# Choosing experts for two sequences at once, with dummy products in the first steps and six shared units ahead of the routed ones

## What was changed

Sequences 0 and 1, and 2 and 3, are each chosen in one pass over four tiles instead of two passes over two. The choices fall in steps 3, 5 and 6 (before: one in each of the steps 2 to 6); sequences 5 to 7 are still chosen behind the steps. In steps 1, 2 and 4 the split of the expert weights moves ahead of the rotation. The second set of row numbers comes from a table of its own, filled once, and ScalarE copies it; GpSimd's addition for each sequence is gone. GpSimd places rows one step later, and those of sequences 3 and 4 both in step 6; the first of sequence 5's four transfers goes ahead of the last norm. The low part of the biases moves from VectorE to GpSimd. TensorE gets 8 more dummy products in step -1, 9 in step 0 and 6 in step 1. Of the 8 shared units, 6 now come ahead of the routed ones and 2 behind.

```diff
-NS0 = 4
+NS0 = 6
+PAIRS = (0, 2)
...
             def choose_first(b):
-                n = NSEL * b
-                dS = dall[:, 2 * b:2 * b + 2, :]
-                dve.wait_ge(s_lg, b + 1)
-                v.tensor_tensor(lg[:, :, :], Rb[:, 0:2 * NE].rearrange("p (j e) -> p j e", j=2),
-                                rb.rearrange("p (o e) -> p o e", o=1).broadcast_to([P, 2, NE]), ALU.add).then_inc(s_sel, 1)
+                n, w = sel_base(b), tiles(b)
+                dS = dall[:, 2 * b:2 * b + w, :]
+                dve.wait_ge(s_lg, b + w // 2)
+                c0 = 2 * (b % 2)
+                v.tensor_tensor(lg[:, 0:w, :], Rb[:, c0 * NE:(c0 + w) * NE].rearrange("p (j e) -> p j e", j=w),
+                                rb.rearrange("p (o e) -> p o e", o=1).broadcast_to([P, w, NE]), ALU.add).then_inc(s_sel, 1)
...
# GpSimd
-            def route_rows(b):
-
-                if b == 0:
+            def route_rows(b, part=(0, 1, 2, 3)):
+                if b == 0 and part[0] == 0:
                     pool.wait_ge(s_fill, 16 * (NROW // (P * FILL)))
-                pool.wait_ge(s_rows, 2 * b + 2)
-                r1 = rows[:, b % 4, 1, :, P:RW]
-                gp.tensor_tensor(r1, r1, ones[:, 0:2 * (RW - P)].rearrange("p (j f) -> p j f", j=2),
-                                 ALU.add).then_inc(s_row1, 1)
-                pool.wait_ge(s_row1, b + 1)
-                pool.wait_ge(s_pos, NPOS * (b + 1))
-                for c in range(2):
-                    for j in range(2):
-                        gp.indirect_dma_start(
...
+                pool.wait_ge(s_rows, 3 * b + 3)
+                pool.wait_ge(s_pos, NPOS * rank_calls(b))
+                for q in part:
+                    gp.indirect_dma_start(
...
             def step(k):
                 if live(k, 2):
-                    if k > 1:
-                        pool.wait_ge(s_sel, NSEL * (k - 1))
+                    if chooses(k) is not None:
+                        pool.wait_ge(s_sel, sel_base(chooses(k) + 2))
                     distances(k + 2)
                     spots(k + 2)
+                if live(k, -2):
+                    low_part(k - 2)
...
-                if live(k, -2):
+                if live(k, -3):
+                    route_rows(k - 3)
+                if k == NSEQ - 2:
                     route_rows(k - 2)
-                if live(k, -1):
-                    low_part(k - 1)
...
             steps(step)
+            low_part(NSEQ - 3)
             ln_rows(NSEQ - 2)
             rms_rows(NSEQ - 1)
+            route_rows(NSEQ - 3, (0,))
             ln_rows(NSEQ - 1)
-            route_rows(NSEQ - 3)
+            route_rows(NSEQ - 3, (1, 2, 3))
             route_rows(NSEQ - 2)
             route_rows(NSEQ - 1)
...
# ScalarE
-                for c in range(2):
-                    ac.copy(rows[:, b % 4, c, :, :], hid[:, 2 * b:2 * b + 2, :]).then_inc(s_rows, 1)
+                ac.copy(rows[:, b % 4, 0, :, :], hid[:, 2 * b:2 * b + 2, :]).then_inc(s_rows, 1)
+                ac.copy(rows[:, b % 4, 1, :, 0:P], hid[:, 2 * b:2 * b + 2, 0:P]).then_inc(s_rows, 1)
+                ac.copy(rows[:, b % 4, 1, :, P:RW], second_id[:, 2 * b:2 * b + 2, :]).then_inc(s_rows, 1)
...
# VectorE
-                if live(k, -2):
-                    choose_first(k - 2)
-                    choose_second(k - 2)
+                if k in (1, 2, 4):
+                    split_low(k + 1)
+                if chooses(k) is not None:
+                    choose_first(chooses(k))
+                    choose_second(chooses(k))
...
-                if live(k, 0) and k > 0:
+                if k in (3, 5, 6):
                     split_low(k + 1)
-                if live(k, -2):
-                    positions(k - 2)
+                if chooses(k) is not None:
+                    positions(chooses(k))
...
-            bias_low()
             steps(step)
             weigh(NSEQ - 1)
             residual(NSEQ - 2)
             statistics(NSEQ - 2)
+            choose_first(NSEQ - 3)
             gated(NSEQ - 1)
-            choose_first(NSEQ - 3)
...
# TensorE
-                    keep_warm(1, 4)
+                    keep_warm(1, 12)
...
-                if live(k, -2):
-                    rank(k - 2)
+                if chooses(k) is not None:
+                    rank(chooses(k))
                 if live(k, 0):
                     sum_squares(k)
-                if live(k, -2):
+                if live(k, -1):
                     pe.wait_ge(s_x1p, 2 * k)
-                    if k == 2:
-                        pe.wait_ge(s_cst, 17)
                     hold_clock(7, 6)
...
+                if k == 0:
+                    pe.wait_ge(s_cst, 17)
+                    hold_clock(1, 9)
...
-            add_routed(0)
-            carry(6)
-            add_routed(1)
-            carry(7)
-            for c in range(2, NCH):
+            for c in range(NCH - 2):
                 add_routed(c)
+                if c > 2 and c < 5:
+                    carry(c + 3)
+            add_routed(NCH - 2)
+            add_routed(NCH - 1)
...
+def tiles(b):
+
+    return 4 if b in PAIRS else 2
...
+def chooses(k):
+
+    return {3: 0, 5: 2, 6: 4}.get(k)
```

More of the change, by code:

```diff
@@ L79, in build @@
         half = sb("half", [P, 4])
+        second_id = sb("second_id", [P, NT, RW - P])
         epsr = sb("epsr", [P, 2])
@@ L132, in build @@
         x1l = sb("x1l", [P, T], F16)
[L134 to L139, removed]
+        lg = sb("lg", [P, 4, NE])
+        d2 = sb("d2", [P, 4, NE])
+        q1 = sb("q1", [P, 4, NE])
+        q2 = sb("q2", [P, 4, NE])
+        q3 = sb("q3", [P, 4, NE])
+        o12 = sb("o12", [P, 2, 4, NE])
         chosen = sb("chosen", [P, NT, NE])
-        rr = sb("rr", [P, 4, 2])
-        im8 = sb("im8", [P, 2, NE])
+        rr = sb("rr", [P, 4, 4])
+        im8 = sb("im8", [P, 4, NE])
         below = sb("below", [P, P])
@@ L145, in build @@
         part0 = sb("part0", [P, NE])
-        pq = sb("pq", [P, 2, 2, NE])
-        pf = sb("pf", [P, 4])
+        pq = sb("pq", [P, 2, 4, NE])
+        pf = sb("pf", [P, 2, 4])
         posu = sb("posu", [P, 4, 4], U32)
@@ L280, in build @@
         s_b2 = sem("s_b2")
+        s_b2w = sem("s_b2w")
         s_one = sem("s_one")
@@ L284, in build @@
         s_rows = sem("s_rows")
-        s_row1 = sem("s_row1")
+        s_sid = sem("s_sid")
         s_sel = sem("s_sel")
@@ L448, in _ @@
                     allow_small_or_imprecise_dtypes=True).then_inc(s_cst, 1)
+            gp.iota(second_id[:, :, :], pattern=[[2 * P, NT], [0, RW - P]], base=1, channel_multiplier=2,
+                    allow_small_or_imprecise_dtypes=True).then_inc(s_sid, 1)
             gp.memset(one16[:, :], 0.0).then_inc(s_one, 1)
@@ L468, in _ @@
                                  base=32 * q, pattern=[[1, 32]], channel_multiplier=-1).then_inc(s_eye, 1)
+            pool.wait_ge(s_eye, 5)
+            pool.wait_ge(s_b2, 1)
+            gp.tensor_scalar(b2a[32:33, :, :], b2a[32:33, :, :], WS, None, ALU.mult).then_inc(s_b2w, 1)
+            pool.wait_ge(s_b2w, 1)
+            gp.tensor_tensor(b2p[32:33, :, :], b2a[32:33, :, :], b2h[32:33, :, :], ALU.subtract).then_inc(s_b2w, 1)
+            pool.wait_ge(s_b2w, 2)
             pool.wait_ge(s_dt, 1)
@@ L517, in low_part @@
                 gp.tensor_tensor(x1l[:, bass.ts(b, L)], x1Tb[:, b % 2, :], x1h[:, bass.ts(b, L)], ALU.subtract).then_inc(s_x1l, 1)
-            def route_rows(b):
-                if b == 0:
+            def route_rows(b, part=(0, 1, 2, 3)):
+                if b == 0 and part[0] == 0:
                     pool.wait_ge(s_fill, 16 * (NROW // (P * FILL)))
-                pool.wait_ge(s_rows, 2 * b + 2)
-                r1 = rows[:, b % 4, 1, :, P:RW]
-                gp.tensor_tensor(r1, r1, ones[:, 0:2 * (RW - P)].rearrange("p (j f) -> p j f", j=2),
-                                 ALU.add).then_inc(s_row1, 1)
-                pool.wait_ge(s_row1, b + 1)
-                pool.wait_ge(s_pos, NPOS * (b + 1))
-                for c in range(2):
-                    for j in range(2):
-                        gp.indirect_dma_start(
-                            out=xg, out_offset=bass.IndirectOffsetOnAxis(ap=posu[:, b % 4, 2 * c + j:2 * c + j + 1], axis=0),
-                            in_=rows[:, b % 4, c, j, :], in_offset=None).then_inc(s_xg[b % 4], 16)
+                pool.wait_ge(s_rows, 3 * b + 3)
+                pool.wait_ge(s_pos, NPOS * rank_calls(b))
+                for q in part:
+                    gp.indirect_dma_start(
+                        out=xg, out_offset=bass.IndirectOffsetOnAxis(ap=posu[:, b % 4, q:q + 1], axis=0),
+                        in_=rows[:, b % 4, q // 2, q % 2, :], in_offset=None).then_inc(s_xg[b % 4], 16)
             def step(k):
                 if live(k, 2):
-                    if k > 1:
-                        pool.wait_ge(s_sel, NSEL * (k - 1))
+                    if chooses(k) is not None:
+                        pool.wait_ge(s_sel, sel_base(chooses(k) + 2))
```

(94 more changed lines are left out.)

17 lines of the change are left out of this document (6 added, 11 removed).

## The computation

```python
x = hidden                                        # (8, 256, 128)
x = layernorm(x + ssm(x))                         # projections, rope, scan, gate, rms, W_out
h_shared = gelu(x @ shared_w1 + shared_b1) @ shared_w2 + shared_b2
routing = softmax(x @ router_w + router_b)        # 8 experts
sel_w, sel_idx = top_k(routing, 2)
sel_w = sel_w / (sum(sel_w) + 1e-9)
for e in range(8):                                # each 128 -> 512 -> 128
    y = gelu(x @ exp_w1[e] + exp_b1[e]) @ exp_w2[e] + exp_b2[e]
    residual += combine[:, e:e+1] * y             # combine holds sel_w at sel_idx
x = layernorm(x + h_shared + residual)
```

## Where the time went without the edit

| what | before |
|---|---|
| median of 3 runs | 282.28 us |
| profiled execution: time, span | 279.46 us, 277.7 us |
| TensorE (PE) busy | 238.7 us, 86% |
| VectorE (DVE) busy | 211.5 us, 76% |
| ScalarE (ACT) busy | 172.4 us, 62% |
| GpSimd (POOL) busy | 159.7 us, 57% |
| mean granted TensorE clock | 0.949 |

### One profiled run, no edit

One profiled execution on the slowest core, in us unless ns is written; L12 is line 12 of the kernel. 1 busy time (PEld: TensorE's weight loads), 2 busy tenths in 40 slices (PEclk: granted clock), 3 DMA queues, 4 the chain that ended last, 5 costly groups with the idle time before them and its releaser, 6 DMA issues.

```text
span 277.7 us, 6981 instructions
## 1 busy us (share of the span) xinstructions
PE 238.7 (86%) x2209; PEld 191.3 (69%) x2209; DVE 211.5 (76%) x553; ACT 172.4 (62%) x439; POOL 159.7 (57%) x213
## 2 busy tenths in 40 slices
PE   8998696879997787879988739999999999999970
PEld 3876355557665665646645638888888888899970
DVE  1149989586999999999777998777778777778470
ACT  2578286964564747466253924677888888874071
POOL 8266457252679788785757710166665655674180
PEclk9999979895999999989999959999999999999996
DMA  7746999842120403030101111122222223101831
GB/s 221 277 180 208 270 409 382 339 154 78 49 68 0 116 2 106 10 107 10 43 11 49 51 49 42 41 81 67 70 72 67 71 79 83 56 14 32 270 97 57
DMA packets 22165, 30.46 MB, mean 110 GB/s; under 512 B 3088, under 2 KB 17111, under 8 KB 22132
## 3 DMA queue, kind: packets, MB, share of 16 engines
q1 hardware_dynamic: 18928, 25.04, 27.5%
q0 software_dynamic: 2496, 4.27, 4.7%
q10 hardware_dynamic: 708, 0.72, 0.8%
HBM read 15.88 MB, written 15.04 MB: 111 GB/s over the span
## 4 chain that ended last, share of the span: by engine, by line
PE 36%; POOL 9%; issue 4%; DVE 4%; DMA 2%; ACT 1%; SPq 0%; POOLq 0%; ACTq 0%; DVEq 0%
PE ps L1436 7%; PE ps L1435 5%; POOL routed_rows L531 5%; PE ps L1437 5%; PE ps L1379 4%; PE ps L1381 4%; PE ps L1380 4%; PE ps L1396 2%; PE ps L1430 2%; PE ps L1494 1%; POOL frs L583 1%; DMA routed_rows<-rows,posu 1%; DMA cum<-routed_rows 1%; POOL rstd L513 1%; PE ps L1501 0%
## 5 line engine op out<-in xcount | busy, mean ns | idle before, releaser
L557 POOL DMA_INDIRECT routed_results<-cum,idall x46 | 48.1, 1045 | 44.7 <-ACT cum L752 36.7
L1436 PE MATMUL ps<-w2p,U 128*128 (+1 forms) x248 | 49.2, 224 | 0.1
L1435 PE MATMUL ps<-w2p,V 128*128 (+1 forms) x248 | 49.0, 224 | 0.0
L1437 PE MATMUL ps<-w2p,U 128*128 (+1 forms) x248 | 48.6, 222 | 0.0
L1036 DVE TENSOR_TENSOR V<-dt,U 128x512 f16<-128x512 f32 x62 | 42.9, 692 | 2.1
L1034 DVE CAST U<-dt 128x512 f16<-128x512 f32 x62 | 28.6, 461 | 19.1 <-PE ps L1437 15.3
L531 POOL DMA_INDIRECT routed_rows<-rows,posu x32 | 31.9, 998 | 9.7 <-issue 7.3
L744 ACT ACTIVATE dt<-ps,bcur 128x256 f32<-128x256 f32 x92 | 36.1, 483 | 0.0
L1436 PEld LDWEIGHTS ps<-w2p,U 128*128 128x128 f16 x248 | 24.5, 99 | 3.0 <-issue 0.5
L1435 PEld LDWEIGHTS ps<-w2p,V 128*128 128x128 f16 x248 | 24.5, 99 | 1.4
L1379 PE MATMUL ps<-xh,sc 128*128 128x256 f16 x92 | 25.1, 273 | 0.2 <-ACT dt L744 0.2
(11 more groups left out here) (232 smaller groups left out, 657.4 us busy)
## 6 DMA issues: line engine op xcount, KB each, us to landing
routed_rows<-filler SPq DMA_DIRECT2D x13, 660.0 KB, 8.2
cum<-routed_rows SPq DMA_DIRECT2D x23, 132.0 KB
w1r<-in_w SPq DMA_DIRECT2D x9, 256.0 KB, 2.7
w2r<-in_w SPq DMA_DIRECT2D x9, 256.0 KB, 3.1
cum<-cum_rows SPq DMA_DIRECT2D x4, 512.0 KB, 7.9
dt<-cum_rows SPq DMA_DIRECT2D x4, 512.0 KB, 4.9
hid<-in_hidden SPq DMA_DIRECT2D x4, 256.0 KB, 5.5
cosT<-routed_results SPq DMA_DIRECT2D x4, 256.0 KB, 3.8
```

The source lines that it names most:

```text
L557: gp.indirect_dma_start(out=yk, out_offset=bass.IndirectOffsetOnAxis(ap=idall[:, r, s:s + 1], axis=0), in_=yr[:, r % 4, s, :], in_offset=None,
L1435: te.matmul(to, gl[:, par, c0:c0 + P], w2e[:, f, 0, :], start=False, stop=False)
L1436: te.matmul(to, gh[:, par, c0:c0 + P], w2e[:, f, 1, :], start=False, stop=False)
L1437: m = te.matmul(to, gh[:, par, c0:c0 + P], w2e[:, f, 0, :], start=False, stop=(f == FC - 1))
```

## On the chip

Slower: a run takes 2.5% more time than it did.

| kernel | median | lowest to highest | ratio to before, 95% |
|---|---|---|---|
| before | 282.72 us (4 runs) | 280.8 to 283.9 | 1 |
| after | 289.62 us (4 runs) | 287.77 to 291.52 | 1.025 [1.016, 1.034] |

The change makes the kernel 6.9 us slower at the median, 2.5%. Medians are over all executions; ratios leave out those that fell into a slower state, so the two can differ by some tenths of a per cent. Positions are therefore compared as distances from a mark inside each trace, and sizes of effects are taken from medians. The mark is the last weighting of scores: VectorE's product of scores and decays (`Pm`) for the last sequence.

What follows compares the result with a forecast made beforehand. VectorE was taken as busiest in the steps, TensorE close behind. Gains of 1.5 us from the steps and 6.5 us from the wait, less 1.5 us at the end, made 6.5 us: 275.8 us, range 269.5 to 280.5.

Steps and rivals of the forecast that it cites:

- The four added transfers delay the last norms, so the rows land only about 2 us earlier, and the first shared unit starts where it did.: GpSimd's last step: eight transfers there, twelve behind, 1.27 us each; routed rows about 2 us earlier, first shared unit unmoved.
- 4.5 us earlier in the steps: Sequence steps: two lose their choice, 1.5 to 2 us each, plus about 1.5 us from clock; last step 4.5 us earlier.
- The estimate of 13 us of TensorE work in a step: Steps without a choice: TensorE's own work of some 13 us sets the pace, so VectorE's saving passes on only partly.
- Dummy products lift the slow clock of the early stretch: TensorE, early stretch: added dummy products should lift the 0.55 clock, worth about 1.5 us.
- 6.5 us from two more shared units over the wait for rows: TensorE before the first routed rows: two more shared units cover the 5.9 us wait and slow clock behind, about 6.5 us.
- 1.5 us of wait at the end: Kernel's end: two units fewer ahead of the sums, so about 1.5 us of wait for loads of routed results appears.
- The rival: Last norms and tail: delayed norms and exposed tail cost 9 us together, more than the wait gives; 285 us, slower 0.06.

Runs made afterwards that it cites:

- the four variants of the changed kernel: Kernel after with last norms ahead of moved transfers (281.67 us), bias work back on VectorE (290.69 us), both (281.88 us), or sequence 5's first transfer moved back (290.37 us).

## Afterwards

### Why the prediction was wrong

The forecast was 275.8 us, 6.5 us faster; measured were 289.6 us, 6.9 us slower (before 282.7 us).

**Main cause.** GpSimd works through its queue in order. The change puts eight indirect transfers in its last step where four had been, and right behind them stands the norm of sequence 6, a small operation that the whole end of routing hangs on. Each transfer takes 1.27 us from start to start, so four more are worth 5.1 us; measured from the last weighting of scores (VectorE's last product of scores and decays), the norm was used 4.6 us later, at 10.45 instead of 5.87 us. VectorE waits 5.7 us for it; the rest of the choice of sequence 5 stands behind that norm in VectorE's program; TensorE stands still for 5.0 us until it gets that choice. Behind the standstill TensorE's granted clock is at 0.59 over 9 us, and the work queued on it in order (rankings, turns, and dummy products, whose results nobody uses) takes up to 1.9 times as long: six dummies 2.72 us instead of 1.46 us. That adds 3.2 us, 2.1 of them on ten dummy products. The end of routing, from the last weighting to the first shared unit, so grows by 7.7 us, from 18.5 to 26.3 us. With the change kept but the norms ahead of the moved transfers the kernel took 281.7 us and this stretch 18.7 us; with only the new order put into the kernel before, it took 290.0 us and 28.7 us. So the order is both needed and enough for the loss of 7 to 9 us. Its weight lies on the four transfers ahead of the norm of sequence 6: with only the one transfer ahead of sequence 7's norm moved back, the kernel stayed at 290.4 us.

The Trainium skill, "Perfetto Trace Analysis", section "Tensor Engine Instruction (MATMUL, LD_WEIGHTS)", says that the queues of ScalarE, VectorE and GpSimd are strictly first in, first out. The trace agrees: the norm's inputs were ready at 137.50 us and it ran at 143.97 us, behind the transfers and one split of 0.68 us that stood ahead of it.

Point by point:

- **"The four added transfers delay the last norms, so the rows land only about 2 us earlier, and the first shared unit starts where it did."** This is the step that failed and turned a gain into a loss. The delay of the norms was seen, and the eight and twelve transfers were counted rightly, but the delay was charged to the routed rows alone. The norms also release the choice, and through it TensorE's rankings and the last turns of x, which the first shared unit waits for. Forecast for the start of the first unit: no delay. Measured against the last weighting: 7.7 us later, of which 4.6 us stand already at TensorE's ranking of sequence 5, from the four transfers, and 3.2 us, as the trace reads, are work on TensorE at the slow clock. The rows were not 2 us earlier but later: the last transfer ended 34.2 us behind the last weighting, against 26.8 us in before.
- **4.5 us earlier in the steps** (3 us of choice operations saved on VectorE twice, of which 1.5 to 2 us a step pass on, and 1.5 us from the clock). VectorE did become freer: from the first to the last weighting it was busy 79.2 us, in before 87.1 us. But this stretch took 98.9 us in both, and 96.6 to 98.2 us in the four variants of the changed kernel that were run. The old steps with only GpSimd's order changed took 96.1 us. So no gain over all steps stands out from what differs from run to run. Single steps, from one weighting to the next, say why. Step 4, which lost its choice, took 13.0 to 13.4 us in the changed kernel and its variants, against 14.6 and 14.8 us with the old steps: some 1.5 us, near the forecast. In step 2, which lost its choice too, no gain is clear (14.0 to 14.4 us against 16.5 and 13.9). And step 1, where the split of expert weights moved ahead, became longer: 15.2 to 17.0 us against 13.9 and 14.3. The estimate of 13 us of TensorE work in a step was somewhat high; TensorE was busy 12.0 us of 14.6 in before. The sum also gave the steps 1.5 us although, by the step above, the first shared unit was to start where it did; it names no path for them.
- **Dummy products lift the slow clock of the early stretch**, worth 1.5 us. It moved instead. In after TensorE waits 4.53 us for ScalarE in front of the third projection, which itself stands behind expert weights that are still being loaded (ScalarE waits 3.72 us for them, 0.83 us in before), and then runs at 0.53 over 61 to 66 us. The projection takes 2.08 us, against 1.13 us in before. From the second to the third weighting after took 17.0 us and before 13.9 us; later steps were shorter by about as much. Whether the early split of weights causes this was not tested alone and stays open.
- **6.5 us from two more shared units over the wait for rows.** Measured: nothing. Six units ahead in the kernel before, with nothing else changed, took 283.2 us, ratio 1.005 [1.000, 1.011]. In after the wait for rows (5.9 us) is indeed gone, but TensorE waits 4.7 us for VectorE instead, and it was VectorE's time that ran there already. From 159 to 163 us in before, while TensorE did nothing, VectorE was busy 3.93 us of 4. It split the shared units' activations into two float16 parts, 1.1 us for each half unit (one conversion took 1.80 us there instead of 0.42), and just ahead of that it had made the row tables (155.1 to 158.2). The last of these parts was done at 163.87 us, just as the rows let TensorE go on (163.93). Two more units bring it four more such half units, some 4.5 us. From 177.28 to 190 us in after VectorE is busy 11.76 us of 12.72 and TensorE only 9.93. This is the second step that failed, and alone it would have missed the time as well: with the norms put first the kernel still took 281.7 us, 5.9 us above the forecast. Idle time of TensorE was counted as free for the whole unit, but a unit needs a second engine that had none.
- **1.5 us of wait at the end.** Right in kind and near in size: forecast were 1.5 us, and the first sum waits 2.25 us for the loads of routed results, which it did not do before. From the first unit to the first sum before took 109.7 us and after 111.6 us; with the norms in front, 112.2 us.
- **The rival**, that delayed norms and exposed tail cost together 9 us, more than the wait gives (285 us), named the right cause, and had too small a price because it still counted 6.5 us of gain. Its chance of 0.06 was far too low for a delay that the argument itself named but left out of the sum.

The Trainium skill, "TensorE: Matmul & The Clock Gate", section "HAM oscillation — how this bites in real kernels", describes a TensorE that stops to wait, there for a DMA, is throttled, and begins its next piece cold. This trace shows the same behind a wait for another engine: 5.0 us of standstill, then a clock of 0.59 over 9 us, near the lower of the two levels (1.2 of 2.4 GHz); with the order alone, 5.7 us of standstill, then 0.50 over 12 us.

What stays open: how much the paired choice, the early split and the dummy products give or cost each by themselves, the dummies behind the standstill among them; none was run alone or taken out. Together with the six units, and with the last norms put ahead of the moved transfers, they come to 1.000 [0.996, 1.004] of the time before.

### What to carry to other kernels

When a change moves transfers on an engine that also computes, look for the next small operation behind them in that queue and follow what it releases to the end; here 5 us of transfers ahead of two tiny operations cost 7 to 9 us, and putting the norms first gave all of it back. An idle engine is not a free slot for a unit of work that needs two: check that the other engine has idle time in the same stretch, in its own row. If an argument names a delay, its price belongs in the sum, along every path that leads from it.

### What the runs showed of the hardware

- An indirect transfer of 128 rows occupied GpSimd's queue 0.96 to 1.05 us in the last step, and 1.27 us from start to start; the two operations of the norm behind it took 0.20 and 0.72 us. The transfers, not the arithmetic, fill the queue there.
- Products meant to hold TensorE's clock run slowly themselves behind a standstill. Queued in order ahead of the work that the chain needs, they lengthen it: six took 2.72 us instead of 1.46 us, and eight, in the kernel with one transfer moved back, 3.11 us instead of 1.89 us. A norm that was 4.6 to 5.3 us late thereby became a delay of 7.7 to 10.2 us at the first shared unit, and bringing the last norm 2.4 us forward gave nothing back while TensorE ran at 0.50. What the end of routing would take without these products, which may also have helped the clock to rise again, was not tried.
